# One block for both attention and expert layers, with the head of each stage issued inside the tail of the stage before it

**Profile.** The page is one execution under the profiler, slowest core; times in us unless marked ns, Lnnn a source line. Parts: engine busy times, 40 slices in busy tenths (PEclk is TensorE's granted clock), DMA queues, the critical chain, the costliest instruction groups (busy, mean ns, idle before and its releaser), DMA issues. The chain is left out here.

```text
span 959.2 us, 18724 instructions
## 1 busy us (share of the span) xinstructions
PE 809.1 (84%) x6130; PEld 665.6 (69%) x6130; DVE 540.6 (56%) x1632; ACT 491.3 (51%) x779; POOL 320.6 (33%) x366
## 2 busy tenths in 40 slices
PE   1899986998549999859999998479988769999997
PEld 1666665988226677638999998246666558888887
DVE  4899994453437778733556554246776534444442
ACT  0366664002327777745555554237777544555553
POOL 3211115700403443243344332413553353333332
PEclk9999996999559999978999999559999969999999
DMA  3740000000064464200000000254646000000000
GB/s 83 174 55 0 0 0 1 1 0 1 14 135 92 90 123 92 51 1 2 0 0 0 0 0 1 55 110 92 127 92 121 1 0 10 9 8 8 8 8 17
DMA packets 27566, 37.95 MB, mean 40 GB/s; under 512 B 9288, under 2 KB 24352, under 8 KB 27424
## 3 DMA queue, kind: packets, MB, share of 16 engines
q1 hardware_dynamic: 27520, 37.36, 18.7%
HBM read 25.06 MB, written 12.29 MB: 39 GB/s over the span
## 5 line engine op out<-in xcount | busy, mean ns | idle before, releaser
L1584 ACT ACTIVATE ff_b_h<-ps,b 128x512 f32<-128x512 f32 x192 | 128.8, 687 | 121.7 <-PE ps L1509 121.5
L1517 PE MATMUL ps<-w,ff_b_h 128*128 128x96 f32 x1536 | 181.8, 275 | 6.7 <-ACT ff_b_fT L1573 6.7
L1517 PEld LDWEIGHTS ps<-w,ff_b_h 128*128 128x128 f32 x1536 | 178.5, 192 | 10.5 <-issue 7.3
L1657 DVE SCALAR_TENSOR_TENSOR tok<-ps,ff_b_gate,tok 128x96 f32 (+1 forms) x224 | 56.0, 311 | 137.0 <-PE ps L1517 137.0
L1314 DVE TENSOR_REDUCE at_b_mf<-ps 128x4 f32<-128x1024 f32 (+2 forms) x96 | 100.2, 1080 | 33.3 <-PE ps L1052 33.3
L995 POOL TENSOR_SCALAR_AFFINE_SELECT at_b_pT<-at_b_pT 128x768 f32<-128x768 f32 x64 | 66.0, 1032 | 152.2 <-ACT at_b_pT L1238 151.5
L1050 PE MATMUL ps<-keys,at_b_qs 96*128 96x256 bf16 (+1 forms) x384 | 74.7, 279 | 33.7 <-DMA keys<-at_parts 26.2
L618 DVE SCALAR_TENSOR_TENSOR ca_qk<-ps,dw,ca_qk 96x225 f32<-96x225 f32 (+1 forms) x256 | 97.6, 447 | 2.1 <-ACT ca_qk L467 2.1
L1238 ACT ACTIVATE at_b_pT<-ps 128x1024 f32<-128x1024 f32 (+2 forms) x96 | 86.8, 916 | 23.2 <-PE ps L1057 20.8
L1509 PE MATMUL ps<-ff_b_xh,ff_b_wh 96*128 96x512 f32 x192 | 81.7, 425 | 2.5 <-POOL ff_b_xl L1451 2.5
L1050 PEld LDWEIGHTS ps<-keys,at_b_qs 96*128 96x128 bf16 x384 | 40.0, 105 | 54.0 <-issue 31.8
(11 more groups left out here) (231 smaller groups left out, 1534.0 us busy)
## 6 DMA issues: line engine op xcount, KB each, us to landing
at_parts<-at_b_part SPq DMA_DIRECT2D x96, 96.0 KB
at_b_qs<-at_parts SPq DMA_DIRECT2D x16, 288.0 KB, 4.2
keys<-at_parts SPq DMA_DIRECT2D x16, 288.0 KB, 5.3
at_b_qs<-at_parts SPq DMA_DIRECT2D x16, 192.0 KB, 5.7
keys<-at_parts SPq DMA_DIRECT2D x16, 192.0 KB, 6.3
w<-in_L_ffn_w SPq DMA_DIRECT2D x4, 576.0 KB
chan<-in_x SPq DMA_DIRECT2D x4, 384.0 KB, 5.4
at_b_qs<-at_parts SPq DMA_DIRECT2D x16, 96.0 KB, 6.5
```

The source lines that it names most:

```text
L1517: ins = nc.tensor.matmul(ps[:, 6 + e % 2, C * t:C * (t + 1)], h[:, e % 2, j, P * t:P * (t + 1)], f.w2[:, e * HC + j, :], start=(j == 0), s ...
L1584: nc.scalar.activation(h[:, e % 2, j, :], ps[:, 3 * (e % 2) + j, :], ACT.Gelu, bias=f.b1[:, e * HC + j:e * HC + j + 1]).then_inc(s_h, 1)
L1657: ins = nc.vector.scalar_tensor_tensor(fin[:, t, :] if last and e == E - 1 else tok, ps[:, 6 + e % 2, C * t:C * (t + 1)], gate[:, tile, e] ...
```

**Old kernel.**

| | us |
|---|---|
| median of three runs | 959.2 (958.6 to 959.73) |
| the profiled execution | 960.89 |
| span of its trace, first to last instruction | 959.2 |
| PE busy in the span | 809.1 (84%) |
| DVE, ACT, POOL busy | 540.6, 491.3, 320.6 |
| mean granted TensorE clock | 0.917 of full |

**Task.**

```
x = x + L0_conv(groupnorm(x))            # channel attention with a 3x3 depthwise convolution
x = L1_conv(x)                           # pointwise, 13x13 depthwise, gelu
t = x as tokens: 16 images x 256 tokens x 96 channels
t = t + L2_attn(layernorm(t))            # 6 heads of 16; the diagonal is masked out
t = t + L2_ffn(layernorm(t))             # 4 experts of 96 -> 384 -> 96, gates: softmax, best two, renormalised
t = t + L3_attn(layernorm(t))            # 6 heads of 16; causal mask
t = t + L3_ffn(layernorm(t))             # as L2_ffn, with other weights
return t as images
```

**Modification.**

`token_attention` and `experts` become one function, `token_layers`, with one block. The buffers exist once and serve both layers (a `Names` object `L2` or `L3` carries what differs). Three things move:

- At the end of an attention layer, the head of the experts: body end-2 (`gates == 1`) splits W1, norms and turns the first pair's tokens; body end-1 (`gates == 2`) makes their gates. The drain is interleaved with the first pair's experts 0 and 1.
- At the end of layer 2's experts: parts 6 and 7 make the heads of layer 3's attention pairs 8 and 9 (`pair`), up to and with the DMAs of the stacks.
- At the start: POOL's memset of the row of ones (L1447 before) now stands ahead of layer 2's first `normed`.

New waits keep the shared banks and buffers apart: PE waits for `s_r1` before part 7, for `f_xT` and `f_nm` in the last two bodies, and for `f_ac` in body 8; ACT and POOL wait for the last layer-2 product before they write W1's parts of layer 3.

```diff
@@ PE, body @@
                     turn_maxima(i, 0)
+                    pe.wait_ge(s_mx, 6 * i + 3)
                     if ahead:
-                        pe.wait_ge(s_mx, 6 * i + 3)
-                        queries_keys(i + 2, slot)
+                        queries_keys(L, i + 2, slot, 0)
+                    if gates == 1:
+                        turn_tokens(L.first)
+                    if gates == 2:
+                        gate_products(L, L.first)
...
+                    if gates == 1:
+                        pe.wait_ge(f_xT, L.first + 1)
+                    if gates == 2:
+                        pe.wait_ge(f_nm, L.first + 1)
@@ PE, a part from expert 2 on @@
+                def rest_of_part(L, i, ahead, pair):
+                    hidden(L, i, 2)
+                    result(L, i, 1)
+                    hidden(L, i, 3)
+                    pe.wait_ge(f_h, i * EH + 3 * HC + 1)
+                    if ahead:
+                        turn_tokens(i + 1)
+                    if pair == L3.first:
+                        turn(pair, 1)
+                    elif pair:
+                        turn(pair, 0)
+                        values(L3, pair - 1, 0)
+                    result(L, i, 2)
+                    if ahead:
+                        gate_products(L, i + 1)
+                    if pair:
+                        queries_keys(L3, pair, pair % 2, qk_bank(pair))
+                    result(L, i, 3)
@@ PE, at the head of part 7 @@
+                    if pair == L3.first + 1:
+                        pe.wait_ge(s_r1, L3.first + 1)
@@ PE, drain, from the last transposed scores on @@
+                    transposed_scores(L, last, 1, 1, 2)
+                    pe.wait_ge(f_w, 2 + 2 * L.last)
+                    pe.wait_ge(f_xl, first + 2)
+                    pe.wait_ge(s_ex, 6 * last + 5)
+                    hidden(L, first, 0)
+                    turn_out(last, 0)
+                    pe.wait_ge(s_tk, 2 * last + 1)
+                    weighted_values(L, last, 1, 1)
+                    project(L, last, 0)
+                    hidden(L, first, 1)
+                    turn_weighted(last, 1)
+                    pe.wait_ge(s_tk, 2 * last + 2)
+                    result(L, first, 0)
+                    turn_out(last, 1)
+                    project(L, last, 1)
+                    pe.wait_ge(s_tk, 2 * last + 3)
+                    rest_of_part(L, first, True, None)
@@ ACT, body, after rows(i, slot, 0) @@
+                    if gates == 1:
+                        weights_high(L)
@@ ACT, body, after weights(L, i, 0, 0) @@
+                    if gates == 1:
+                        tokens_high(L.first)
+                    if gates == 2:
+                        gate_exponential(L.first)
@@ ACT, after a part's last gelu @@
+                def next_part(L, i, ahead, pair):
+                    if pair:
+                        normed(pair, pair % 2, 1 if pair == L3.first else 0)
+                    if ahead:
+                        tokens_high(i + 1)
+                    if pair == L3.first + 1:
+                        values(pair - 1, 0)
+                    if ahead:
+                        nc.scalar.preload_act_table(ACT.Exp)
+                        gate_exponential(i + 1)
+                        nc.scalar.preload_act_table(ACT.Gelu)
+                    if pair:
+                        high(pair, qk_bank(pair))
@@ DVE, in rest_of_part @@
+                    expert(L, i, 1)
+                    if pair == L3.first + 1:
+                        lows(L3.first)
@@ POOL, at the end of the last two bodies @@
+                    if gates == 1:
+                        weights_low(L)
+                    if gates == 2:
+                        low(L.first)
```

More of the change, by code:

```diff
@@ L999, in body @@
+                def body(L, i, back, ahead, gates):
                     if back:
[L1000 removed]
+                        masked(L, i - 1, 1)
                     if ahead:
[L1002 to L1003 removed]
+                        normed(L, i + 3)
+                    masked(L, i, 0)
                     if back == 2:
[L1005 to L1008 removed]
@@ new lines, in part_ @@
+                def part_(L, i, ahead, pair):
+                    if pair is not None:
+                        normed(L3, pair)
+                    if ahead:
+                        low(i + 1)
+                        biases(L, i + 1)
+                for i in range(3):
+                    normed(L2, i)
+                attention(L2)
+                part_(L2, 0, True, None)
+                parts(part_, L2, pool)
+                normed(L3, L3.first + 2)
+                attention(L3)
+                part_(L3, L3.first, True, None)
@@ L1296, in _ @@
+                middle(0)
+                values(0, 0)
+                high(1, 0)
+                middle(1)
+                bodies(body, L2, act)
+                drain(L2)
+                parts(part_, L2, act)
+                nc.scalar.preload_act_table(ACT.Exp)
+                middle(L3.first + 1)
+                bodies(body, L3, act)
+                drain(L3)
+                parts(part_, L3, act)
+                keep_output(L3.end - 1)
             @block.vector
             def _(dve):
-                def rests(i):
+                for s in (f_ac, f_tb):
+                    dve.sem_inc(s, 2 if s is f_ac else 1)
@@ L1695 @@
+                lows(1)
+                bodies(body, L2, dve)
+                drain(L2)
+                parts(part_, L2, dve)
+                lows(L3.first + 1)
+                bodies(body, L3, dve)
+                drain(L3)
+                parts(part_, L3, dve)
 GATE_STEPS = 14
```

881 lines of the change are left out of this document (428 added, 453 removed).

**Forecast.** PE was taken to bound all four stages, with time to gain at the seams. Savings of 12.2 + 11.5 + 22.0 - 0.7 = 45.0 us off 960.9 give 915.9, 914 as a median; range 905 to 926.

**After the run.** New time over old: 0.956, so faster.

The changed kernel takes 916.9 us (median of 4, 915.9 to 918.2) against 958.9 (958.4 to 959.7): a ratio of 0.956, 95% interval 0.9545 to 0.958. The forecast was 914, its range 905 to 926.

What follows compares the result with a forecast made beforehand.

Steps and rivals of the forecast that it cites:

- start: Start of layer 2: POOL's memset ahead of the first norm costs 0.7 us, between 0 and 1.7.
- end of layer 2's attention: Last transposed scores to expert 2 in layer 2: 14.7 us saved less 2.5 for the moved head, 12.2 net.
- handover: From layer 2's experts to layer 3's attention: heads of pairs 8 and 9 under the experts save 22.0 us.
- end of layer 3's attention: Last transposed scores to expert 2 in layer 3: 14.0 us saved less 2.5 for the moved head, 11.5 net.
- 12.1 us to expert 2: End of each attention layer: 4.40 drain, 6.79 two experts and a result, 0.9 waits, for 26.8 and 26.1 before.
- 2.5 for the head in the bodies: Experts' head in an attention layer's last two bodies: PE's 1.5 us plus 1.0 for DVE, ends 0 and 5.2.
- the margin of 0.1 us: Head of part 7: ACT done at 580.2, PE arriving at 580.25, so the wait for `s_r1` loses nothing.
- The rival that the seam is moved and not closed: Layer 3's start: pair 8's chain 5 us later, or last two bodies 5.2 longer each; 920 us, chance 0.10.
- The last 1.7 us: Handover: 22.0 us taken, a little above 20.3, because the clock need not wait 22 us to rise.
- the first rival: Clock holds through the handover: 28.4 us saved in place of 22.0, time 907.8 us; chance 0.17.
- the lower end: Handover with body 8 at the lower clock for 18.2 us: body 9 starts 20.3 us earlier than before.
- the 12 us of that rival: Drains at the lower clock through 12.1 us: 11.2 us a layer at most, 925 or 937 us; chance 0.13.

Runs made afterwards that it cites:

- e6: Changed kernel with W1's split moved from the sixth to the first body of each attention layer: 920.4 us, ratio 0.959.
- e7: Changed kernel with the ends of both attention layers undone inside the one block (drain, experts' head, then experts 0 and 1), handover kept: 938.4 us, ratio 0.979.
- e2: Changed kernel without interleaving in both layers: drain first, then experts 0 and 1 and the first result: 927.5 us, ratio 0.967.
- e3: Changed kernel with POOL's norms of pairs 8 and 9 ahead of the bias terms of parts 5 and 6: 911.7 us, ratio 0.953.
- e4: Changed kernel plus 18 unread expert products on PE between the last expert result and pair 8's first scores: 918.2 us, ratio 0.955.
- e10: Changed kernel plus unread products on PE: 18 ahead of pair 8 and 5, 6 and 6 in body 8's waits: 911.6 us, ratio 0.951.
- e11: Changed kernel with pairs 8 and 9's heads in parts 5 and 6, early norms, later pair 7 statistics, 5, 6 and 6 unread products in body 8: 904.0 us.
- e12: e11 plus 12 small unread identity products in the drain of both attention layers: 904.1 us, ratio 0.942.

**Why the prediction was right, and where it was off.**

| term | predicted | measured |
|---|---|---|
| start | +0.7 | +1.1 at the first scores; -1.0 at the end of pair 5 |
| end of layer 2's attention | -12.2 | -15.0 + 1.8 + 0.3 = -12.9 |
| handover | -22.0 | -26.6 + 8.7 + 0.7 = -17.2 |
| end of layer 3's attention | -11.5 | -15.1 + 1.7 + 1.6 = -11.8 |
| rest | 0 | +0.2 |
| sum | -45.0 | -42.7 |

That the sum is off by only 2.3 us is in part luck: the handover brought 4.8 less than forecast, and the start, which is chance (below), 1.7 more.

**Ends of attention: right.** Predicted 12.1 us to expert 2, measured 11.8 and 11.1; the two waits left, ahead of the last `project` and behind it, are 0.46 and 0.45 in both layers, 0.9. Predicted 2.5 for the head in the bodies, measured 2.1 and 3.3, but the split of that number was wrong: POOL's hold on DVE, which stood behind 1.0 of it, is there and costs nothing in layer 2 (e6; in layer 3 nothing could be read). In layer 2 it is PE's own turn and gate products, 0.44 + 0.86 us from start to start, and 0.8 of waits. The engine was right, DVE, but not the reason: its own norm of the experts' tokens stands ahead of body 6's maxima, and PE waits for these where it did not before, in e6 as here (1.43 us in layer 3's body 14):

```profile
377.80 1.21 DVE L1667 TENSOR_TENSOR ff_xn<-tok,mv 128x384 f32<-128x384 f32 x1
379.04 0.56 DVE L1670 TENSOR_TENSOR ff_xn<-ff_xn,rstd 128x384 f32<-128x384 f32 x1
```
```profile
380.79 0.28 PE L1163 MATMUL ps<-keys,at_qs 96*128 96x256 bf16 x1 [1.62 <-DVE at_mf L1605]
```

In layer 3, 1.6 of the 3.3 is half clock in the drain, from 729 to 732. e7 shows that interleaving and head are worth 21.5 us of the time together, and e2 that the interleaving alone is 3.8 and 2.4.

**Handover: right in kind, 4.8 us too large.** PE's work in parts 6 and 7 was taken at 5.5; the parts grew by 8.7. The step that failed is to price a head that four engines make by PE's own products alone: I followed ACT's and DVE's chain to `s_r1`, where the margin of 0.1 us came out as a wait of 0.16, and did not follow POOL, whose norms of pairs 8 and 9 stand behind the bias terms of parts 6 and 7. The two waits are 1.32 and 1.47, and e3 takes them away. The rival that the seam is moved and not closed came nearest, at 0.10, but its list of causes did not have POOL's norms. The gap was 4.25 for 5.0, body 8 took the 18.2 us forecast, released by the DMA, at clock 0.50 as expected. The last 1.7 us, taken because the clock might rise early, did not come: behind body 8 the half clock went on for over 5 us, 4 before, and "8" and the bodies behind it are together 0.7 longer.

**The clock.** It does not hold through the handover, as forecast, but e4 and e10 show why: PE's idle times in body 8 bring it down as well as the 4.25 us ahead of it. With all filled, the first rival's gain appears: 6.2 us in "8", where it had priced 6.4 above the forecast, and 8.1 above the lower end, near which the run came out. The drains ran at half clock for some 3 us each, as in layer 2 before, and not for the 12 us of that rival: the hidden products at 417.05 and 733.82 found the clock at 1.00.

**Table loads.** The two switches in part 6 take 1.28 us each, and behind the second, where nothing is waited for, ACT goes on at once:

```profile
564.17 1.28 ACT L1554 ACT_TABLE_LOAD   x1
565.47 1.01 ACT L1434 CAST at_part<-ps 96x1024 bf16<-96x1024 f32 x1
```

0.02 us, as in the earlier trace rows. The Trainium skill ("ScalarE: Activation LUTs", What ACT_TABLE_LOAD costs) adds a drain of 1.38 us to a switch; no run here shows one.

**Start.** The memset takes 0.52 us and the first turn comes 0.7 later, as forecast (251.43 and 252.15, released by POOL in both). The 2.1 us that come back behind it are clock: its half stretch around the first scores ended 7 us earlier. No edit of mine touches that stretch, and it varies from profile to profile; I count it as chance.

**What to carry to other kernels.**

Work moved under a busy engine costs that engine's own time plus every wait that the other engines' queues put into it: follow the moved step on each engine, and ask what stands ahead of it there (here POOL's bias terms, 2.8 us, and in four of six kernels some half clock behind the wait). When a wait goes, look for the next one in line and move that too: norms, stacks, then statistics took the kernel from 916.9 to 906.0. A thin stretch of an engine whose granted clock falls in it can be cheaper with useless work in its waits (e10, e11); what goes beyond a wait is paid for (e12's drains, "T", are 7.5 and 7.2 us with the products, 6.9 and 6.2 at full clock without them, as in e2).
